# A delta-rule attention and mixture-of-experts phase, regrouped into five roles on five consecutive chunks, with the router one body later

**Profile.** One profiled execution on the slowest core, in us unless ns is written; L12 is line 12 of the kernel. 1 busy time (PEld: TensorE's weight loads), 2 busy tenths in 40 slices (PEclk: granted clock), 3 DMA queues, 4 the chain that ended last, 5 costly groups with the idle time before them and its releaser, 6 DMA issues.

```text
span 2584.4 us, 27403 instructions
## 1 busy us (share of the span) xinstructions
PE 2055.9 (80%) x8174; PEld 1407.6 (54%) x8174; DVE 1683.0 (65%) x2322; ACT 1095.2 (42%) x2116; POOL 970.1 (38%) x790
## 2 busy tenths in 40 slices
PE   6799999999811999999235688878888887888878
PEld 4566666666511667766013455555556555655656
DVE  2788888888446322100179979778968788789721
ACT  1577877877500222221122343344334334433432
POOL 0000000000001142331257768666856767687620
PEclk7899999999955999999666898988888988899878
DMA  3000000000020132320321222122212220222000
GB/s 137 2 24 13 23 23 12 23 22 11 22 82 11 44 72 57 91 70 11 96 72 41 53 68 64 41 49 62 69 33 57 59 67 27 66 60 66 19 19 9
DMA packets 103607, 119.27 MB, mean 46 GB/s; under 512 B 34903, under 2 KB 93351, under 8 KB 101210
## 3 DMA queue, kind: packets, MB, share of 16 engines
q1 hardware_dynamic: 86534, 101.93, 13.7%
q0 software_dynamic: 11520, 10.85, 2.5%
q10 hardware_dynamic: 5460, 5.41, 0.7%
HBM read 68.60 MB, written 49.52 MB: 46 GB/s over the span
## 4 chain that ended last, share of the span: by engine, by line
PE 28%; ACT 11%; DVE 8%; issue 2%; ACTq 1%; POOL 1%; DMA 1%; SPq 0%; DVEq 0%; POOLq 0%
PE d_py L1889 13%; PE d_pj L1773 6%; ACT d_xw L2041 4%; PE d_py L1773 3%; PE d_pj L1882 2%; PE d_po L1949 2%; DVE d_state L2178 2%; DVE d_pk L2172 2%; DVE d_outer L2175 1%; DVE d_mk L2169 1%; PE d_pj L1771 1%; ACT d_pr L1991 1%; ACTq L2058 1%; ACT d_dd L1969 1%; PE d_py L1771 1%
## 5 line engine op out<-in xcount | busy, mean ns | idle before, releaser
L1706 POOL TENSOR_TENSOR d_mq<-d_state,d_qkvb 128x1024 f32<-128x1024 f32 x165 | 389.2, 2359 | 293.2 <-DVE d_state L2178 290.9
L1889 PE MATMUL d_py<-d_wex,d_xt 128*128 128x256 f32 x1344 | 361.1, 423 | 73.3 <-ACT d_xt L2049 73.3
L1889 PEld LDWEIGHTS d_py<-d_wex,d_xt 128*128 128x128 f32 x1344 | 276.3, 214 | 127.8 <-ACT d_xt L2049 88.7
L1714 POOL TENSOR_TENSOR d_fold<-d_mq 128x512 f32<-128x512 f32 x165 | 226.6, 1373 | 29.4 <-POOL d_mq L1706 17.9
L2178 DVE TENSOR_TENSOR d_state<-d_state,d_outer 128x1024 f32<-128x1024 f32 x165 | 228.5, 1385 | 10.0 <-POOL d_mq L1706 4.1
L341 POOL COPY h<-imgs 128x148 f32 (+1 forms) x16 | 6.3, 399 | 604.3 <-DVE xh L907 585.7
L2172 DVE TENSOR_REDUCE d_pk<-d_mk 128x64 f32<-128x1088 f32 x165 | 213.7, 1295 | 21.2 <-POOL d_mk L1692 6.8
L2169 DVE TENSOR_TENSOR d_mk<-d_state,d_pk 128x1024 f32<-128x1024 f32 x165 | 200.4, 1215 | 16.9 <-issue 12.7
L2175 DVE TENSOR_TENSOR d_outer<-d_u,d_pk 128x1024 f32<-128x1024 f32 x165 | 201.4, 1220 | 6.5 <-DVE d_u L2174 0.9
L2049 ACT ACTIVATE d_xt<-d_pj 128x512 f32<-128x512 f32 x168 | 95.1, 589 | 241.2 <-PE d_pj L1882 241.2
L1773 PE MATMUL d_pj<-d_wqkvb,d_nt 128*128 128x512 f32 x336 | 189.5, 692 | 0.0
(11 more groups left out here) (283 smaller groups left out, 3877.3 us busy)
## 6 DMA issues: line engine op xcount, KB each, us to landing
proj_rows<-d_pr SPq DMA_DIRECT2D x42, 512.0 KB, 2.6
d_qkvb<-proj_rows SPq DMA_DIRECT2D x56, 384.0 KB, 6.9
e_w<-in_w SPq DMA_DIRECT2D x8, 1028.0 KB
e_w<-in_w SPq DMA_DIRECT2D x8, 1024.0 KB
d_h<-acc_rows SPq DMA_DIRECT2D x42, 128.0 KB
o_rows<-d_o SPq DMA_DIRECT2D x56, 96.0 KB, 2.1
d_otm<-o_rows SPq DMA_DIRECT2D x42, 128.0 KB, 2.2
out_dram<-d_outb ACTq DMA_DIRECT2D x41, 128.0 KB
```

The costliest lines, as they stand in the source:

```text
L1706: V.tensor_tensor(heads(mq[t % 2][:]), heads(S[:]), along_i(D[c.par][:, t, 0:HD]), ALU.mult).then_inc(s_mq, 1)
L1714: V.tensor_tensor(out, x[:, :, 0:DH // 2], x[:, :, DH // 2:], ALU.add).then_inc(s_fold, 1)
L1889: last = V.matmul(py[:, 0:C], xt[q % 2][:, n // CT, c, :], wex[:, c, e * C:(e + 1) * C], start=False, stop=q == 3 and n == 2 * CT - 1)
```

**Old kernel.**

| what | value |
|---|---|
| time, median of three runs | 2585.16 us (2580.98 to 2593.46) |
| the profiled execution, its own time | 2586.16 us |
| span of its trace | 2584.4 us |
| granted TensorE clock, mean of the span | 0.888 |
| busy PE / PEld / DVE / ACT / POOL | 80% / 54% / 65% / 42% / 38% |
| steps of the recurrence, first and last start | 1308.0 and 2461.0 us |

**Reference program.**

```python
normed = (x - mu) * lax.rsqrt(var + LN_EPS) * ln_g + ln_b
proj = normed @ w_qkvb + b_qkvb
q, k, v, beta_pre = jnp.split(proj, 4, axis=-1)
beta = jax.nn.sigmoid(beta_pre)
...
k = k / jnp.maximum(jnp.linalg.norm(k, axis=-1, keepdims=True), NORM_EPS)
S0 = jnp.zeros((b, NH, D, D), x.dtype)

def step(S, inp):
    q_t, k_t, v_t, beta_t = inp
    retrieval = jnp.einsum('bhij,bhj->bhi', S, k_t)
    S = S + jnp.einsum('bhi,bhj->bhij', beta_t * (v_t - retrieval), k_t)
    o_t = jnp.einsum('bhij,bhj->bhi', S, q_t)
    return (S, o_t)
...
return x + scan_out @ w_out + b_out
...
logits = jnp.einsum('bsd,ed->bse', x, router_w) + router_b      # 8 experts
probs = jax.nn.softmax(logits, axis=-1)
weights = jnp.max(probs, axis=-1)
top1 = jnp.argmax(probs, axis=-1)
y_all = jnp.einsum('bsd,eod->bseo', x, expert_w) + expert_b
y = jnp.take_along_axis(y_all, top1[:, :, None, None], axis=2)[:, :, 0, :]
out = y * weights[:, :, None]
```

**Patch.** Only the third phase changes, and in it the order of the work and the waits; the arithmetic per chunk stays, but for one small copy. Each engine gets one body with five arguments: n2, n1, c, p, r are chunks c+2, c+1, c, c-1, c-2, and a chunk that does not exist is skipped. There is no prologue: the bodies run from c = -2 to NCH + 1, eight of them as four turns of a loop. Inside the body the long helpers are cut into pieces of one tile, one pair of experts or one step, and the pieces of different roles are interleaved in a written-out order. The logits go to the spare half of bank `po` and from there by ScalarE into `lgt` in SBUF, and VectorE's router work on a chunk moves from the end of one body to after steps 2 and 3 of the next. The third sum over four steps moves to the start of the next body. All sums of steps now go to `po[:, 0:C]`, one copy for each four steps. All weighted tiles, the last chunk's too, are made on ScalarE.

```diff
+        lgt = sb("lgt", [128, NT3, E8])
...
-        def schedule(eng, body, prologue):
-
-            prologue()
-            for c in range(3):
-                body(Turn(c), True, True, c >= 1, c >= 2)
-            with eng.Fori(0, (NCH - 3 - 3) // 2) as it:
-                for k in range(2):
-                    body(Turn(3 + k, it), True, True, True, True)
-            body(Turn(NCH - 3), True, True, True, True)
-            body(Turn(NCH - 2), True, True, True, True, False)
-            body(Turn(NCH - 1), False, True, True, True)
-            body(Turn(NCH), False, False, True, True)
-            body(Turn(NCH + 1), False, False, False, True)
-
-        assert (NCH - 4) % 2 == 0
+        LEAD = 4
+
+        def chunk(k):
+
+            return k if k.it is not None or 0 <= k.off < NCH else None
+
+        def capped(v, n):
+
+            return min(v, n) if isinstance(v, int) else v
+
+        def schedule(eng, body):
+
+            def period(c):
+                body(*(chunk(c + n) for n in (2, 1, 0, -1, -2)))
+
+            for c in range(-2, LEAD):
+                period(Turn(c))
+            with eng.Fori(0, (NCH - 2 - LEAD) // 2) as it:
+                for n in range(2):
+                    period(Turn(LEAD + n, it))
+            for c in range(NCH - 2, NCH + 2):
+                period(Turn(c))
+
+        assert (NCH - 2 - LEAD) % 2 == 0
...
+            def store_o(k):
+                sp.wait_ge(s_oev, k.of(NOB, NOB))
+                sp.sem_inc(s_turn, 1)
+                for g in range(HG):
+                    sp.dma_start(o_rows[bass.ds(k.of(CH, 0), CH), :, g * HD:(g + 1) * HD].rearrange("t b n -> b t n"),
+                                 O[k.par][32 * g:32 * g + 32, :, :]).then_inc(s_ost, 16)
+            @stage
+            def load_o(k):
+                sp.wait_ge(s_ost, k.of(16 * HG, 16 * HG))
+                sp.sem_inc(s_turn, 1)
+                wait(sp, s_ott, k.of(NT3, 0))
+                sp.sem_inc(s_turn, 1)
+                for i in range(NT3):
+                    sp.dma_start(otm[:, i, :], o_rows[bass.ds(k.of(CH, TT * i), TT)].rearrange("t b n -> (t b) n")).then_inc(s_otl, 16)
+            def body(n2, n1, c, p, r):
+                store_o(p)
+                load_o(p)
+                load_h2(n2)
+                store_proj(n1)
+                load_qkvb(n1)
...
+            def body(n2, n1, c, p, r):
+                times_q(c, 0)
+                value(c, 2)
+                halves(c, 0)
+                times_q(c, 1)
+                value(c, 3)
+                halves(c, 1)
+                value(c, 4)
+                times_q(c, 2)
+                halves(c, 2)
+                times_q(c, 3)
+                halves(c, 3)
+                value(c, 5)
+                times_q(c, 4)
+                value(c, 6)
+                value(c, 7)
+                halves(c, 4)
+                times_q(c, 5)
+                halves(c, 5)
+                times_q(c, 6)
+                value(c, 8)
+                add_base(p)
+                halves(c, 6)
+                value(c, 9)
+                times_q(c, 7)
+                value(c, 10)
+                halves(c, 7)
+                rstd3(p)
+                times_q(c, 8)
+                value(c, 11)
+                halves(c, 8)
+                times_q(c, 9)
+                halves(c, 9)
+                beta_sum(n1)
+                times_q(c, 10)
+                value(n1, 0)
+                halves(c, 10)
+                times_q(c, 11)
+                value(n1, 1)
+                halves(c, 11)
+                rstd1(n2)
...
-            def post_b(k, prep, ahead):
-                def turn_tile(i):
-                    if i < 2:
-                        if prep:
-                            pe.wait_ge(s_nte, k.of(NT3, 2 * NT3 + 2 + i))
-                        else:
-                            pe.wait_ge(s_ote, k.of(NT3, NT3))
-                    else:
-                        pe.wait_ge(s_dte, k.of(NT3, 1))
-                    pe.wait_ge(s_ddn, k.of(NT3, i + 1))
-                    transposes(pt[i % 2], dd[k.par][:, i, :], s_dtt)
-
-                def multiply_tile(i):
-                    pe.wait_ge(s_dte, k.of(NT3, i + 1))
-                    if i == 0:
-                        pe.wait_ge(s_woe, k.of(NT3, NT3))
-                        wait(pe, s_oe, k.of(NT3, -ahead))
-                    return product(py[:, C + i * E8:C + (i + 1) * E8], dtile[i], wrt, B_RT, E8)
-
-                turn_tile(0)
-                turn_tile(1)
-                multiply_tile(0)
-                turn_tile(2)
-                multiply_tile(1)
-                multiply_tile(2).then_inc(s_lg, 1)
...
+            def logits(k, i):
+                pe.wait_ge(s_dte, k.of(NT3, i + 1))
+                if i == 0:
+                    pe.wait_ge(s_oev, capped(k.of(NOB, NOB + 2), NOB * NCH))
+                last = product(po[:, C + i * E8:C + (i + 1) * E8], dtile[i], wrt, B_RT, E8)
+                if i == NT3 - 1:
+                    last.then_inc(s_lg, 1)
...
-            def body(c, prep, delta, post, routed, loads=True):
-                if c.it is None and c.off == 1:
-                    pe.wait_ge(s_ld2, 16 * 4)
-                if routed:
-                    pe.wait_ge(s_h3, c.of(1, -1))
-                    weights(c + (-2))
-                    routed_tile(c + (-2), 0, post, prep)
-                if post:
-                    post_a(c + (-1))
-                if prep:
-                    prep_chunk(c + 1, post)
-                if delta:
-                    reduce_steps(c, 0)
-                if routed:
-                    routed_tile(c + (-2), 1, post, prep)
-                if prep:
-                    reduce_steps(c, 1)
-                if post and not delta:
-                    post_b(c + (-1), prep, 1)
-                if routed:
-                    routed_tile(c + (-2), 2, post and not delta, prep)
-                if post and delta:
-                    post_b(c + (-1), prep, 0)
-                if delta and not prep:
-                    reduce_steps(c, 1)
-                if delta:
-                    reduce_steps(c, 2)
...
+            def body(n2, n1, c, p, r):
+                if p is not None and p.it is None and p.off == 0:
+                    pe.wait_ge(s_ld2, 16 * 4)
+                reduce(p, 2)
+                turn_norm(n1, 0)
+                turn_norm(n1, 1)
+                project(n1, 0)
+                turn_o(p, 0)
+                turn_norm(n1, 2)
+                project(n1, 1)
+                turn_o(p, 1)
+                project_out(p, 0)
+                project(n1, 2)
+                turn_o(p, 2)
+                project_out(p, 1)
+                turn_weights(r)
+                turn_pair(r, 0, 0)
+                turn_pair(r, 0, 1)
+                reduce(c, 0)
+                project_out(p, 2)
+                turn_pair(r, 0, 2)
+                turn_pair(r, 0, 3)
+                multiply_pair(r, 0, 0)
+                multiply_pair(r, 0, 1)
+                turn_pair(r, 1, 0)
+                multiply_pair(r, 0, 2)
+                multiply_pair(r, 0, 3)
+                turn_pair(r, 1, 1)
+                turn_pair(r, 1, 2)
+                multiply_pair(r, 1, 0)
+                turn_d(p, 0)
+                turn_pair(r, 1, 3)
+                multiply_pair(r, 1, 1)
+                reduce(c, 1)
+                multiply_pair(r, 1, 2)
+                turn_pair(r, 2, 0)
+                turn_d(p, 1)
+                turn_pair(r, 2, 1)
+                multiply_pair(r, 1, 3)
+                turn_d(p, 2)
+                logits(p, 0)
+                multiply_pair(r, 2, 0)
+                logits(p, 1)
+                turn_pair(r, 2, 2)
+                multiply_pair(r, 2, 1)
+                turn_pair(r, 2, 3)
+                logits(p, 2)
+                multiply_pair(r, 2, 2)
+                multiply_pair(r, 2, 3)
...
+            def logits_out(k):
+                act.wait_ge(s_lg, k.of(1, 1))
+                wait(act, s_ls, k.of(1, 0))
+                V.activation(lgt[:].rearrange("p i e -> p (i e)"), po[:, C:C + NT3 * E8], ACT.Copy).then_inc(s_lge, 1)
...
+            def body(n2, n1, c, p, r):
+                norm_row(n1, 0)
+                norm_row(n1, 1)
+                reduced(p, 2)
+                normed(n1, 0)
+                normed(n1, 1)
+                norm_row(n1, 2)
+                exps(r)
+                projected(n1, 0)
+                normed(n1, 2)
+                turned_o(p, 0)
+                projected(n1, 1)
+                projected_out(p, 0)
+                turned_o(p, 1)
+                weigh_tile(r, 0)
+                projected(n1, 2)
+                turned_weights(r)
+                projected_out(p, 1)
+                turned_o(p, 2)
+                turned_pair(r, 0, 0)
+                weigh_tile(r, 1)
+                turned_pair(r, 0, 1)
+                projected_out(p, 2)
+                weigh_tile(r, 2)
```

(205 more changed lines are left out.)

432 lines of the change are left out of this document (137 added, 295 removed).

**After the run.** Faster: a run takes 2.9% less time than it did.

The kernel takes 2512.11 us (four runs, 2510.62 to 2513.3) against 2586.55 us before: ratio 0.9711, 95% interval 0.9686 to 0.9736, faster by 74 us. The profiled execution has a span of 2511.4 us against 2584.4 us.

What follows compares the result with a forecast made beforehand. It took VectorE's recurrence and TensorE to hold each other up in the third phase. 134.6 us of waits removed, less 33 given back and 6 at the end, about 95 off 2585, gave 2490; predicted 2488 us, range 2448 to 2550.

Steps and rivals of the forecast that it cites:

- the logits being read some 11 us later: Third phase: logits read two steps into the next body, so TensorE may finish late without stopping VectorE's recurrence.
- the 16 idle us: Third phase: TensorE, busy about 71 us of a body, idles for 16, partly behind ScalarE's copies.
- the forecast's way to no gain: Third phase: TensorE and ScalarE wait at each piece, TensorE sole limit at 87 us, 2592 us; chance within 0.5%: 0.06.
- VectorE's need of about 76 us of a body: Third phase: a body of 87.76 us holds 11.04 us of VectorE's idle wait for logits, so it needs about 76.
- What was given back: Third-phase bodies: 2.5 to 3 us each return as waits between TensorE and ScalarE, 30 to 35 us in all.
- The most that the recurrence could give: Third phase: removing all VectorE's waits for logits gives at most 134.6 us, ending near 2450 us.
- The waits of 134.6 us in 12 bodies: Third phase: the sum of VectorE's waits for the router's logits, taken as the recurrence's greatest possible gain.
- 1612.35 us: Third phase: taken as the start of a chunk's last step, behind which the end was judged.
- The end was forecast 5 to 8 us longer: Behind the last step: last chunk's router no longer under a routed tile, ScalarE makes its weighted tiles; 5 to 8 us.
- the ceiling: Third phase: the 134.6 us of VectorE's waits for logits, the most the recurrence can give.
- the 95 forecast: Whole kernel: net gain 134.6 - 33 - 6, about 95 us off 2585.

**Why the prediction was right, and where its steps were off.**

**The direction and the range held.** 2488 us was forecast, within 2448 to 2550; it took 2512.11 us. VectorE's wait for the router's logits, 8 to 12 us of nearly every body, left the recurrence, and a body (the stretch between the first steps of two chunks) fell from about 87 to 80 us.

**The main cause is the new order of the work, not the router's later place.** The forecast put the gain down to the logits being read some 11 us later. That step failed. With the router put back into the body that makes its logits and the new order kept, the kernel took 2475.71 us, 36 us less than with the whole change; VectorE waited only 1.6 us of a body for logits. With the old order kept, and logits copied to SBUF early, the exponentials early and the weights free once read, so that nothing of the router waited for the last routed tile, it took 2583.53 us (ratio to before 0.9982), and 2576.67 us with the second norm moved forward as well. In all three the router stands in the body that makes its logits, so the rest of the change is worth 101 to 108 us. That holds the interleaved pieces, but also the norm's statistics a body earlier, the loop's new form and the third sum's place; no run takes these apart, and moving single blocks of the old order (2583.53 and 2576.67 us) did not find one wait that held it. What the new order removes is seen in TensorE's waits, the kernel before first, then after, 1700 to 2300 us (us in total, times, longest):
```profile
PE d_py L1889 <- ACT d_xt L2049: 36.8, 13, 3.9
PE d_pj L1882 <- ACT d_xw L2041: 16.9, 13, 1.5
PE d_pj L1771 <- ACT d_pr L1991: 15.8, 14, 1.2
```
```profile
PE d_pt L1811 <- ACT d_dd L2064: 52.3, 7, 8.8
PE d_pt L1811 <- DMA d_otm<-o_rows: 11.1, 6, 2.4
...
PE d_pj L1816 <- ACT d_pr L2010: 1.9, 3, 0.9
PE d_py L1916 <- ACT d_xt L2103: 1.8, 4, 0.8
```
Before, 108.0 us of 600 were waits of TensorE, all of them for ScalarE: about 16 us of a body, on top of 71 busy, which is the body of 87 us. A part of them goes back to the router (ScalarE itself waited 12.3 us of the 600 for VectorE's weights), but freeing it in the old order gained 0.2%. After, the waits sum to 89.4 us, 12 us of a body, so most of the 16 idle us stay, as the forecast's way to no gain had it; but they no longer set the body. The largest is for the second norm (52.3 us), and ScalarE's norm itself waits, over GpSimd, for statistics that VectorE makes in its ninth step:
```profile
ACT d_dd L2064 <- POOL d_shift L1710: 70.6, 7, 11.5
```
So here TensorE waits for the recurrence and not the other way round: with a recurrence of 75 us a body, in the run with the router moved by half a step, TensorE kept up and that wait fell to 29.2 us. Without it, the round trip of the attention's output through memory (11.1 us) and the sums of steps (7.0 us), 19.0 us are left of 89.4, or 2.5 us of a body. TensorE's busy time of a body fell as well, from about 72 to 68 us (491.71 and 508.35 us of 600), at a granted clock of 0.89 before and 0.92 after.

**VectorE's need of about 76 us of a body was sized right.** With VectorE's two router blocks moved by half a step the bodies took 74.96 to 75.27 us.

**What was given back was forecast at 2.5 to 3 us of a body, 30 to 35 in all, as waits of TensorE and ScalarE on each other. That step failed in its cause, and its net size came out by luck.** VectorE did not stand idle for them inside the recurrence. Three router operations lasted 2.32, 2.10 and 0.97 us instead of 0.18, because they were placed right behind a state update, where GpSimd starts a product of 2.35 us and then an addition of 1.26 us; each ended 0.03 to 0.04 us behind GpSimd's operation. Moved ahead of the next update, the same operations took 0.18 us and the kernel 2454.29 us, 58 us less. Against these 58 us stand some 26 us of small waits of VectorE that went too and that the forecast put at nothing (for ScalarE's key scales 4.9 us, "issue" 12.7 us in 600): in the run with the blocks moved, the last state update came 142.8 us sooner behind the first step than in the kernel before, where the waits for logits were 116.3. In the kernel before the router ran while VectorE had waited 11 us and GpSimd had nothing to do, so its rows of 0.18 us were no price for another place. The busy time of such rows must be read together with what GpSimd does in that moment.

**The most that the recurrence could give was read too high.** The waits of 134.6 us in 12 bodies came from a window up to 2500 us; the longest of them, 18.3 us, lies behind the last step (2465.09 us), where it held nothing of the recurrence. 116.3 us were left, of which 85.2 reached the last step (92.3 in the 13 bodies, less 7.1 in the last chunk), so 31.1 were missing. One row was misread besides: 1612.35 us is the start of the last state update of a chunk, not of a step; nothing in the sum hangs on it.

**The end was forecast 5 to 8 us longer, by the router no longer overlapped and by weighted tiles on ScalarE. It became 13.4 us longer: the place was right for most of it, the size too small.** TensorE takes up the last chunk's router weights and its first weighted tile, before:
```profile
2549.76 0.49 PE L1868 MATMUL d_pj<-d_ident,d_wm 128*8 128x128 f32 x3 [0.39 <-issue]
2551.94 1.09 PE L1882 MATMUL d_pj<-d_ident,d_xw 128*128 128x128 f32 x8 [1.69 <-DVE d_xw L2263]
```
and after:
```profile
2466.55 0.49 PE L1882 MATMUL d_pj<-d_ident,d_wm 128*8 128x128 f32 x3 [2.82 <-DVE d_wm L2298]
2469.97 2.89 PE L1900 MATMUL d_pj<-d_ident,d_xw 128*128 128x128 f32 x12 [2.93 <-ACT d_xw L2095]
...
2478.45 6.49 PE L1916 MATMUL d_py<-d_wex,d_xt 128*128 128x256 f32 x16
2484.78 0.60 PE L1900 MATMUL d_pj<-d_ident,d_xw 128*128 128x128 f32 x4
2485.22 3.62 PE L1916 MATMUL d_py<-d_wex,d_xt 128*128 128x256 f32 x16
```
From the weights to the end it takes 2584.4 - 2549.76 = 34.6 us before and 2511.4 - 2466.55 = 44.9 after: 10.2 of the 13.4 us. TensorE now waits for the weights, for ScalarE's first weighted tile and then for ScalarE's copies, and behind these waits its clock is at half for 14 us, where before it was full (busy time of PE, PEld, DVE, ACT and POOL, then the granted clock):
```profile
2552.00:2584.00 32.00, 29.90 (x156) 24.71 (x156) 4.17 (x16) 7.99 (x15) 0.00 (x0) 1.00 0.04 12
```
```profile
2470.00:2484.00 14.00, 11.45 (x33) 8.44 (x34) 0.00 (x0) 8.36 (x20) 0.00 (x0) 0.50 0.01 1
```
With the router put back the weights came without a wait, yet this stretch took 45.4 us, so the router's place is not what makes it long; the tiles' way over ScalarE and the slow clock are left, which wasn't tried alone. The other 3.2 us lie between the last state update and the weights, 84.7 us before and 87.9 after. The last chunk has nine steps, and the second norm's statistics stand in the ninth, so TensorE still had two of its three routed tiles to end when the recurrence ended, against one before; and the store and load of the attention's output, which ran under a routed tile before, now leaves TensorE waiting:
```profile
2418.62 1.12 PE L1811 MATMUL d_pt<-d_ident,d_otm 128*128 128x128 f32 x4 [7.38 <-DMA d_otm<-o_rows]
```

The errors in sum: the ceiling 18 us too high, the end 7 us too short, the rest 3 us the other way, which makes 73 us of span out of the 95 forecast.

**What to carry to other kernels.**

When a pipeline's bodies are bound by one engine's in-order waits on another, look at the sum of those waits for a body: moving one block here moved the wait (108.0, 98.2 and 105.8 us of 600 in three orders), while the order of tile-sized, interleaved pieces left 12 of 16 us of a body, 9 of these 12 where the engine waits for the recurrence or for a load and holds nothing up. A wait at a late point, here VectorE's for the logits, names the engine that is behind, but not that its own place is at fault. When small work is moved between the steps of a recurrence, look at what the other engines do in that moment: here half a step, from beside GpSimd's product to its idle time, was worth 58 us. And when a pipeline's order is made for its full bodies, price its end by itself: here the last chunk's routed tiles, with no other chunk beside them, took 10 us longer.

**What the runs showed of the hardware.**

In these traces some operations of VectorE are held while GpSimd works and others are not, by kind and by where their operands lie. While GpSimd's product ran, a tensor_tensor with both inputs in SBUF took 2.32 us and a tensor_scalar 2.10 us instead of 0.18, and the delay shows as the instruction's length, not as idle time; a tensor_reduce at 2028.63 us and a reciprocal at 2026.07 us, both inside GpSimd operations, took 0.18 us. In the kernel before the same subtraction read the logits from PSUM, and in one body it took 0.18 us at the start of a GpSimd product:
```profile
1449.72 0.18 DVE L2213 TENSOR_TENSOR d_lgs<-d_py,d_mx 128x24 f32<-128x24 f32 x1
```
```profile
1449.65 2.34 POOL L1706 TENSOR_TENSOR d_mq<-d_state,d_qkvb 128x1024 f32<-128x1024 f32 x1 [1.26 <-DVE d_state L2178]
```
So the copy of the logits to SBUF gave this subtraction its second SBUF input. The Trainium skill, "SBUF — State Buffer", section "Who interferes with whom", says that VectorE with two SBUF inputs, or in a mode with two ports, contends with GpSimd, for two inputs if the GpSimd operation reads SBUF; that whichever issues first holds the shared ports for its whole instruction; and that on this chip tensor_reduce never contends. These rows agree, all of them with GpSimd first.

A pause of TensorE cost more than its length. In the kernel with the old order, early logits and the router's weights free once read, a wait of 5.72 us was followed by 10 us at a granted clock of 0.50, the 1.2 GHz level, in which eight of the experts' matmuls took 3.72 us against 1.89 a few us later. In the kernel after, a wait of 7.28 us for the second norm has 4 us at a granted clock of 0.50 behind it too (2066 to 2070 us); inside the recurrence it costs nothing, as TensorE has time left there. At the end, where only routed tiles are left, it does: 14 us at 0.50, with sixteen of the experts' matmuls in 6.49 us against 3.62 behind them.
